# PE's attention stage: a loop over two steps in place of fifteen written-out steps

## The chip, the cores and the metric

The kernel runs on one core of one Trainium2 chip. The metric is device time in microseconds (us) of one execution. The program has its own instruction stream for each engine: PE (TensorE), ACT (ScalarE), DVE (VectorE), POOL (GpSimd) and SP (SyncE, which here issues all DMAs). The streams meet only in semaphores.

## The reference

A transformer block on x of shape 32 x 256 x 128 in fp32: attention with a local window, then a mixture of experts, each with its layer norm ahead and its residual behind.

```python
x = x + attention(layernorm(x), w_in, b_in, w_out, b_out)   # 16 heads of 8; key j seen by query i if i-128 <= j <= i
x = x + ffn(layernorm(x), ...)                              # 16 experts of width 64, 4 groups, top 2 groups, top 4 experts
# attention: softmax(q k^T / sqrt(8), masked) v, then the output projection
# ffn: sigmoid scores + bias choose; y = sum over the 4 chosen of weight * down(silu(gate x) * (up x)); plus a shared expert
```

## The kernel before

The 8192 tokens go through in STEPS = 16 steps of 512 tokens, twice: first the attention stage over all steps, with its result x1 kept in a scratch tensor of the chip's memory, then the FFN stage over all steps.

*The attention stage* is a software pipeline. In step c each engine prepares tokens of step c (projection of q and k, splitting them in a high and a low half, row maxima of the scores for the softmax) and attends for step c - 1. On PE this is `body` (line 1391). It calls, interleaved by hand in this order: `scores(i, 0)`, `project_qk`, `scores(i, 1)`, the last part of `project_v`, then `score_maxima(i, 0..7)`, `attend(i, 0..3)` and the remaining `scores`, with `transpose_att`, `transpose_attn` and `project_att` (the way from attention's output to the output projection) twice, and the transposition and three parts of `project_v` for the next step. Its last calls are `transpose_attn(i, 1)`, `project_v(i.next(), 2)` and `project_att(i, 1)`; then the next step opens with `scores(i, 0)`. DVE reduces what `score_maxima` puts in ps_max (`chunk_maxima`, line 880), and PE may write the next maxima only when that is done (`max_free`, line 1276).

*The order of work* on each engine is its program's order. Every helper waits for semaphores by count: a step object `Step(j, c)` gives the count that a wait needs (`count`, `lag`, lines 30 to 37). With `j` None the count is a constant. With `j` a loop's counter it is an expression of that counter, which the engine has to work out and hold in a register:

```python
def count(self, per_step, n):
    fixed = self.c * per_step + n
    return fixed if self.j is None else self.j * (2 * per_step) + fixed
```

*Loops.* `steps` (line 332) runs a stage: `first` once, then a loop on the engine, `Fori(0, 7)`, over two bodies (an odd and an even step, because buffers alternate), then the body of step 15, then `last`. POOL, ACT and DVE use `steps` for both stages, PE for the FFN stage alone (line 1603), SP has loops of its own of this kind. PE's attention stage is written out: lines 1567 to 1570 call `first`, fifteen bodies and `last`, in which the weights of the FFN stage are transposed too. The FFN stage's body on PE is `ffn_body` (line 1582); it ends with nine groups of matmuls into ps_c (`down`, line 1513) and some transposes.

Of the kernel before, what the change touches and what calls it, by code (L numbers as in the profile page):

```python
# [49 lines left out]
def build_block(nc, x, w_in, b_in, w_out, b_out, gate_w, e_bias, gate_proj, up_proj, down_proj,  # L50
# [6 lines left out]
    STEPS = B * S // TOK  # L57
# [32 lines left out]
    with ctx:  # L90
# [241 lines left out]
        def steps(engine, first, body, last):  # L332

            first(Step(None, 0))
            n = (STEPS - 2) // 2
            with engine.Fori(0, n) as j:
                body(Step(j, 1))
                body(Step(j, 2))
            body(Step(None, STEPS - 1))
            last(Step(None, STEPS))  # L340
# [883 lines left out]
        def _(pe):  # L1224
            mm = nc.tensor.matmul

            def transpose_x(i):
                pe.wait_ge(xhat_ready, i.count(1, 1))
                if i.begun:
                    pe.wait_ge(vdiag_ready, i.count(1, 0))  # L1230
                for t in range(NT):
                    last = nc.tensor.transpose(ps_a[:, t * P:(t + 1) * P], xhat[:, t, :], ident[:, :])
                last.then_inc(xtr_done, 1)

            def project_qk(i):
                pe.wait_ge(xT_ready, i.count(1, 1))
                pe.wait_ge(x1_ready, i.lag(2, 0))
                for n, dst in enumerate((ps_b, ps_c)):
                    mm(dst[:, :], wT[:, n, :], xT[:, :], start=True, stop=True).then_inc(qk_done, 1)

            def project_v(i, part):

                pe.wait_ge(xT_ready, i.count(1, 1))
                wv = wT[:, 2, :].rearrange("p (g c d) -> p c g d", g=G, c=C)
                for n in range(part * NB // 2, (part + 1) * NB // 2):
                    for c in range(C):
                        last = mm(ps_a[32 * c:32 * c + 32, n * 32:(n + 1) * 32].rearrange("p (g d) -> p g d", g=G),
                                  xT[:, n * KB:(n + 1) * KB], wv[:, c], start=True, stop=True,
                                  tile_position=(0, 32 * c))
                if part == 3:  # L1250
                    last.then_inc(v_done, 1)
# [17 lines left out]
            def score_maxima(i, u):  # L1269

                b, pair, h = u // 4, (u // 2) % 2, u % 2
                if u == 0:
                    pe.wait_ge(qdiag_ready, i.count(1, 1))
                    pe.wait_ge(high_ready, i.count(2, 2))
                if i.begun or u > 0:
                    pe.wait_ge(max_free, i.count(16, 2 * u))
                windows = []
                for k, n in enumerate(KEY_BANKS[h]):
                    _, at, key0, width = KEYWIN[n]
                    for m in range(2):  # L1280
                        g = 2 * pair + m
                        rows = slice(32 * g, 32 * g + 32)
                        mm(ps_max[m][:, at:at + width], qdiag[rows, b * NB + n, :, :].rearrange("p c k -> p (c k)"),  # L1283
                           hl[rows, 0, 1, b * S + key0:b * S + key0 + width],
                           start=(k == 0), stop=False, skip_group_check=True, tile_position=(32 * g, 0))
                    if width == WIN and windows and windows[-1][3]:
                        windows[-1][2] += 1
                    else:
                        windows.append([at, width, 1, width == WIN and n >= 4, True])
                for w, window in enumerate(windows):  # L1290
                    for m in range(2):
                        g = 2 * pair + m
                        last = masks(ps_max, m, [window], slice(32 * g, 32 * g + 32), (32 * g, 0))
                        if w == len(windows) - 1:
                            last.then_inc(max_full, 1)
# [56 lines left out]
            def transpose_attn(i, b):  # L1352
                pe.wait_ge(att_ready, i.lag(2, b + 1))
                pe.wait_ge(x1_ready, i.lag(2, b))
                for t in range(2):
                    last = nc.tensor.transpose(ps_c[:, t * P:(t + 1) * P], att[:, t, :], ident[:, :])
                last.then_inc(attn_tr_done, 1)
# [13 lines left out]
            for n in range(4):  # L1371
                last = nc.tensor.transpose(ps_b[:, n * P:(n + 1) * P], wraw[:, n, :], ident[:, :])
# [6 lines left out]
            def first(i):  # L1379
                project_qk(i)  # L1380
                for part in range(4):
                    project_v(i, part)
                pe.wait_ge(consts_ready, 1)
                for s in range(8):
                    score_maxima(i, s)
                transpose_x(i.next())
                for part in range(3):
                    project_v(i.next(), part)
                pe.wait_ge(cvec_ready, 1)

            def body(i):
                prep = not (i.j is None and i.c >= STEPS)
                more = not (i.j is None and i.c + 1 >= STEPS)
                scores(i, 0)
                if prep:
                    project_qk(i)
                scores(i, 1)
                if prep:
                    project_v(i, 3)
                    score_maxima(i, 0)  # L1400
                attend(i, 0)
                scores(i, 2)
                if prep:
                    score_maxima(i, 1)
                scores(i, 3)
                if prep:
                    score_maxima(i, 2)
                attend(i, 1)
                if prep:
                    score_maxima(i, 3)  # L1410
                scores(i, 4)
                transpose_att(i, 0)
                scores(i, 5)
                if prep:
                    score_maxima(i, 4)
                transpose_attn(i, 0)
                attend(i, 2)
                if prep:
                    score_maxima(i, 5)
                scores(i, 6)  # L1420
                project_att(i, 0)
                scores(i, 7)
                if prep and more:
                    transpose_x(i.next())
                if prep:
                    score_maxima(i, 6)
                attend(i, 3)
                if prep and more:
                    project_v(i.next(), 0)
                transpose_att(i, 1)  # L1430
                if prep and more:
                    project_v(i.next(), 1)
                if prep:
                    score_maxima(i, 7)
                transpose_attn(i, 1)
                if prep and more:
                    project_v(i.next(), 2)
                project_att(i, 1)
# [91 lines left out]
            def last(i):  # L1530

                pe.wait_ge(ffn_loaded, 16 * 8)
                pe.wait_ge(identb_ready, 1)
                pe.wait_ge(max_free, 16 * STEPS)
                transpose_x1(Step(None, 0))
                scores(i, 0)
                transpose_weight(0)
                transpose_weight(1)
                scores(i, 1)
                attend(i, 0)  # L1540
                pe.wait_ge(fw_low, 1)
                route(Step(None, 0))
                transpose_weight(2)
                scores(i, 2)
                transpose_weight(3)
                scores(i, 3)
                attend(i, 1)
                scores(i, 4)
                transpose_att(i, 0)
                transpose_weight(4)  # L1550
                scores(i, 5)
                transpose_attn(i, 0)
                transpose_weight(5)
                attend(i, 2)
                scores(i, 6)
                transpose_weight(6)
                project_att(i, 0)
                scores(i, 7)
                transpose_weight(7)
                attend(i, 3)  # L1560
                transpose_weight(8)
                transpose_att(i, 1)
                transpose_attn(i, 1)
                project_att(i, 1)
                transpose_x1(Step(None, 1))

            first(Step(None, 0))
            for c in range(1, STEPS):
                body(Step(None, c))
            last(Step(None, STEPS))  # L1570


            pe.wait_ge(x1_ready, 2 * STEPS + CREDIT)
# [55 lines left out]
```

## Time and profile before

| what | value |
|---|---|
| runs of the kernel | 865.29, 873.18, 877.13 us; median 873.18 |
| the profiled execution | 865.29 us, its span 863.6 us |
| mean granted TensorE clock | 0.974 |
| PE busy | 790.6 us, 92% of the span |
| DVE / ACT / POOL busy | 640.7 / 407.8 / 173.6 us |

The span runs from the first to the last instruction. PE is the matmuls, PEld the weight loads, which overlap them; every matmul has its load, and a fp32 matmul shows as two records. The attention steps 1 to 14 lie between about 47 and 415 us, the FFN loop between about 474 and 812 us. A clock of 1.00 is 2.4 GHz, 0.50 is 1.2 GHz. In a waits row "issue" is time in which the engine waited for nothing that the profile shows. The DMA queues called "instruction" (q8, q14) bring the engines' programs.

### The profile page before, as it was taken

The numbers are of one execution on the slowest core, as the hardware profiler recorded it, in microseconds if no ns is written. First come the engines' busy times: TensorE is split into PE (matmuls) and PEld (weight loads), VectorE is DVE, ScalarE is ACT, GpSimd is POOL, SyncE is SP. The second block draws the span as 40 slices with busy tenths as digits, with TensorE's granted clock in tenths as the row PEclk, the third lists the DMA queues.
The fourth block names the chain that finished last, engine by engine and source line by source line (L and its number), as shares of the span: only waits on it lengthen the run. The fifth ranks groups of instructions, "written<-read, shape, count | busy, mean of one in ns | idle before, by whom it ended". The sixth has DMA issues, their size and how long they took to land.

```text
span 863.6 us, 26233 instructions
## 1 busy us (share of the span) xinstructions
PE 790.6 (92%) x9682; PEld 584.5 (68%) x9713; DVE 640.7 (74%) x2037; ACT 407.8 (47%) x765; POOL 173.6 (20%) x290
## 2 busy tenths in 40 slices
PE   3399999999999999999986999999999999999998
PEld 2277787777788777887775666666666666666654
DVE  6867887786877878778754787777777787777764
ACT  2266776766766666667654223333322233332321
POOL 7412202122101222012210221221122221221100
PEclk9599999999999999999998999999999999999999
DMA  4222122232112221232201011111110011110000
GB/s 127 66 77 82 48 71 71 89 89 82 47 52 88 89 87 42 52 89 89 89 15 53 9 38 36 36 36 36 36 36 5 32 36 36 36 36 24 24 13 13
DMA packets 53311, 45.71 MB, mean 53 GB/s; under 512 B 10976, under 2 KB 42992, under 8 KB 53232
## 3 DMA queue, kind: packets, MB, share of 16 engines
q1 hardware_dynamic: 53232, 44.50, 17.1%
q8 instruction: 68, 1.11, 0.6%
q14 instruction: 11, 0.09, 0.0%
HBM read 27.44 MB, written 17.04 MB: 52 GB/s over the span
## 4 chain that ended last, share of the span: by engine, by line
PE 71%; DVE 12%; DMA 5%; ACT 5%; issue 4%; SPq 2%; POOL 0%; DVEq 0%; ACTq 0%; POOLq 0%
PE ps_c L1518 13%; PE ps_att L1334 9%; PE ps_max L1500 5%; PE ps_max L1502 4%; PE ps_sc L1311 4%; PE ps_max L1501 4%; PE ps_sc L1501 3%; PE ps_sc L1502 3%; PE ps_sc L1500 3%; PE ps_max L1283 3%; PE ps_att L1510 3%; DVE chunkmax L885 3%; DMA qk_scratch<-hl 2%; DMA kstack<-qk_scratch 2%; PE ps_c L1520 2%
## 5 line engine op out<-in xcount | busy, mean ns | idle before, releaser
L775 ACT ACTIVATE kdiag<-ps_max 128x512 f32<-128x512 f32 x144 | 86.0, 598 | 223.2 <-PE ps_max L1502 184.0
L885 DVE TENSOR_REDUCE chunkmax<-ps_max 128x16 f32<-128x512 f32 (+1 forms) x256 | 155.3, 648 | 43.5 <-PE ps_max L1265 42.9
L688 ACT ACTIVATE probs<-ps_sc 128x512 f32<-128x512 f32 (+1 forms) x256 | 131.9, 568 | 53.8 <-PE ps_sc L1265 53.7
L1334 PE MATMUL ps_att<-probs,vdiag 128*64 128x160 f32 (+4 forms) x2048 | 126.5, 278 | 3.7 <-ACT probs L688 2.7
L1334 PEld LDWEIGHTS ps_att<-probs,vdiag 128*64 128x64 f32 x2048 | 118.7, 141 | 12.7 <-ACT probs L688 9.5
L1518 PE MATMUL ps_c<-kdiag,wd 128*128 128x512 f32 x256 | 125.4, 592 | 0.0
L1113 DVE TENSOR_TENSOR kdiag<-kdiag,ps_sc 128x512 f32<-128x512 f32 x128 | 87.3, 682 | 12.0 <-PE ps_sc L1502 8.2
L1121 DVE TENSOR_TENSOR kdiag<-kdiag,ps_att 128x512 f32<-128x512 f32 x128 | 87.2, 682 | 10.7 <-PE ps_att L1510 4.1
L1311 PE MATMUL ps_sc<-qstack,kdiag 128*128 128x160 f16 (+4 forms) x1024 | 93.2, 218 | 1.0 <-ACT probs L688 0.8
L1283 PE MATMUL ps_max<-hl,qdiag 32*128 32x160 f16 (+4 forms) x1024 | 50.8, 220 | 37.7 <-DVE chunkmax L885 31.4
L1311 PEld LDWEIGHTS ps_sc<-qstack,kdiag 128*128 128x128 f16 x1024 | 66.9, 97 | 18.9 <-issue 8.6
L1500 PE MATMUL ps_max<-xh,whigh 128*128 128x512 f32 x144 | 78.8, 547 | 0.1
L676 ACT ACTIVATE kdiag<-kstack,stackrow 128x512 f16<-128x512 f16 x96 | 64.1, 722 | 18.2 <-DMA kstack<-qk_scratch 18.2
L559 POOL TENSOR_TENSOR xres<-xin,cvec 128x512 f32<-128x512 f32 x16 | 20.6, 1286 | 238.6 <-DVE x L931 236.7
L1265 PE MATMUL ps_sc<-edges,repeat 128*128 128x32 bf16 (+2 forms) x768 | 66.4, 191 | 0.0
L1283 PEld LDWEIGHTS ps_max<-hl,qdiag 32*128 32x128 f16 x1024 | 32.6, 95 | 48.5 <-DVE chunkmax L885 35.6
L533 POOL TENSOR_TENSOR veps<-meanvar,eps 128x4 f32<-128x4 f32 x32 | 7.6, 238 | 283.6 <-DVE meanvar L848 283.4
L1518 PEld LDWEIGHTS ps_c<-kdiag,wd 128*128 128x128 f32 x256 | 48.3, 189 | 23.7 <-issue 11.5
L1502 PE MATMUL ps_max<-xh,wlow 128*128 128x512 f32 x144 | 57.2, 397 | 0.0
L1501 PE MATMUL ps_max<-xl,whigh 128*128 128x512 f32 x144 | 56.6, 393 | 0.0
L1135 DVE TENSOR_TENSOR result<-ps_b,xres 128x512 f32<-128x512 f32 x16 | 11.1, 691 | 55.6 <-PE ps_b L1527 55.6
L1501 PE MATMUL ps_sc<-xl,whigh 128*128 128x512 f32 x128 | 51.0, 399 | 0.0
(153 smaller groups left out, 1389.9 us busy)
## 6 DMA issues: line engine op xcount, KB each, us to landing
qk_scratch<-hl SPq DMA_DIRECT2D x32, 256.0 KB, 3.8
qstack<-qk_scratch SPq DMA_DIRECT2D x48, 128.0 KB, 2.8
kstack<-qk_scratch SPq DMA_DIRECT2D x48, 128.0 KB, 3.0
xin<-in_L_attn_x_dram SPq DMA_DIRECT2D x16, 256.0 KB, 4.4
x_scratch<-x SPq DMA_DIRECT2D x16, 256.0 KB, 4.3
xin<-x_scratch SPq DMA_DIRECT2D x16, 256.0 KB, 2.8
xres<-x_scratch SPq DMA_DIRECT2D x16, 256.0 KB, 2.7
out_dram<-result SPq DMA_DIRECT2D x16, 256.0 KB, 2.2
```

The lines of the kernel that those rows point to most:

```text
L688: nc.scalar.activation(probs[s % 4][:, at:at + BANK_COLS[h]], ps_sc[h][:, 0:BANK_COLS[h]], ACT.Exp, scale=SCALE).then_inc(probs_ready, 1)
L775: nc.scalar.activation(silu[slot][rows, :], ps_max[slot][rows, :], ACT.Silu).then_inc(silu_ready, 1)
L885: nc.vector.tensor_reduce(chunkmax[:, 2 * pair + m, at:at + CHUNKS[h]], ps_max[m][:, 0:BANK_COLS[h]].rearrange("p (n k) -> p n k", k=KB), ...
L1113: tt(gated[slot][:, :], silu[slot][:, :], ps_sc[slot][:, :], ALU.mult).then_inc(gated_ready, 1)
L1121: tt(inter[p % 3][:, :], gated[(k.parity + p) % 2][:, :], ps_att[:, :], ALU.mult).then_inc(inter_ready, 1)
L1283: mm(ps_max[m][:, at:at + width], qdiag[rows, b * NB + n, :, :].rearrange("p c k -> p (c k)"), hl[rows, 0, 1, b * S + key0:b * S + key0 + ...
L1311: mm(ps_sc[h][:, at:at + width], kdiag[p][:, g, b * NB + m, :, :].rearrange("p c k -> p (c k)"), qstack[p][:, g, b * S + q0:b * S + q0 + w ...
L1334: last = mm(ps_att[64 * gi:64 * gi + 64, gp * S + q0:gp * S + q0 + width], vdiag[p][:, (b * NB + m) * G + g, :], probs[(2 * u + gi) % 4][: ...
L1500: mm(bank[slot][:, :], whigh[:, n, :], xh[q][:, :], start=True, stop=False)
L1501: mm(bank[slot][:, :], whigh[:, n, :], xl[q][:, :], start=False, stop=False)
L1502: last = mm(bank[slot][:, :], wlow[:, n, :], xh[q][:, :], start=False, stop=True)
L1518: last = mm(ps_c[:, :], wd[:, p, :], inter[p % 3][:, :], start=(p == 0), stop=False)
```

## The change

The fifteen written-out bodies of PE's attention stage become a call of `steps`: `first`, a loop of seven passes over the bodies of steps 1 + 2j and 2 + 2j, the body of step 15, and `last`. The bodies are the same functions, called with `Step(j, 1)` and `Step(j, 2)` in the loop.

```diff
-            first(Step(None, 0))
-            for c in range(1, STEPS):
-                body(Step(None, c))
-            last(Step(None, STEPS))
+            steps(pe, first, body, last)
```

`steps`, which is unchanged:

```python
def steps(engine, first, body, last):
    first(Step(None, 0))
    n = (STEPS - 2) // 2
    with engine.Fori(0, n) as j:
        body(Step(j, 1))
        body(Step(j, 2))
    body(Step(None, STEPS - 1))
    last(Step(None, STEPS))
```

## Rows read from the trace of the kernel before

**Rows 1.** The page of the profile: the span, the busy engines, the chain by engine
```profile
span 863.6 us, 26233 instructions
...
PE 790.6 (92%) x9682; PEld 584.5 (68%) x9713; DVE 640.7 (74%) x2037; ACT 407.8 (47%) x765; POOL 173.6 (20%) x290
...
PE 71%; DVE 12%; DMA 5%; ACT 5%; issue 4%; SPq 2%; POOL 0%; DVEq 0%; ACTq 0%; POOLq 0%
```

**Rows 2.** The windows view: one attention step, and two steps of the FFN loop
```profile
core 0: us, PE busy (x) PEld busy (x) DVE busy (x) ACT busy (x) POOL busy (x), PEclk, DMA share, GB/s
...
73.00:98.80 25.80, 23.91 (x509) 20.28 (x509) 20.48 (x63) 17.78 (x34) 4.60 (x6) 1.00 0.25 76
...
500.00:548.70 48.70, 48.65 (x192) 30.71 (x195) 36.80 (x129) 14.50 (x28) 10.46 (x20) 1.00 0.11 33
```

**Rows 3.** The waits view, 47 to 415 us: engine, line, releaser, total, times, longest
```profile
PE ps_max L1283 <- DVE chunkmax L885: 16.8, 28, 0.7
...
PEld ps_sc L1311 <- issue: 8.0, 28, 0.3
PEld ps_c L1239 <- issue: 7.0, 28, 0.5
```

**Rows 4.** The timeline of PEld around the end of a step
```profile
70.10 0.20 PEld L1356 LDWEIGHTS ps_c<-ident,att 128*128 128x128 f32 x2 [0.23 <-DVE att L922]
...
71.44 0.35 PEld L1311 LDWEIGHTS ps_sc<-qstack,kdiag 128*128 128x128 f16 x4
```

**Rows 5.** The timeline of PE in the same stretch and after it
```profile
71.55 0.39 PE L1311 MATMUL ps_sc<-qstack,kdiag 128*128 128x160 f16 x4
...
81.03 0.40 PE L1283 MATMUL ps_max<-hl,qdiag 32*128 32x160 f16 x8 [0.51 <-DVE chunkmax L885]
```

**Rows 6.** The DMA view, 47 to 415 us
```profile
q8 instruction: 56, 0.92, 1.1%
...
xin<-in_L_attn_x_dram SPq DMA_DIRECT2D x13, 256.0 KB, 4.5
...
max_scratch<-rowmaxT SPq DMA_DIRECT2D x27, 8.0 KB, 1.4
```

**Rows 7.** The DMA view, 500 to 800 us: all queues that it lists
```profile
q1 hardware_dynamic: 9927, 9.68, 10.3%
q14 instruction: 2, 0.02, 0.0%
```

**Rows 8.** The chain in order of time: start, duration, what
```profile
98.13 1.09 PE ps_b L1239 x2
...
123.82 1.09 PE ps_b L1239 x2
...
201.52 1.09 PE ps_b L1239 x2
...
228.74 1.09 PE ps_b L1239 x2
...
540.56 2.58 PE ps_c L1518 x6
...
564.84 2.58 PE ps_c L1518 x6
...
589.26 2.58 PE ps_c L1518 x6
```

**Rows 9.** The waits view of PEld, 500 to 800 us
```profile
PEld ps_max L1500 <- issue: 16.2, 52, 0.3
```

**Rows 10.** The timeline of PE in a step in which the clock falls
```profile
205.15 1.90 PE L1334 MATMUL ps_att<-probs,vdiag 128*64 128x160 f32 x32
...
210.16 0.40 PE L1283 MATMUL ps_max<-hl,qdiag 32*128 32x160 f16 x8 [0.51 <-DVE chunkmax L885]
...
210.60 3.13 PE L1334 MATMUL ps_att<-probs,vdiag 128*64 128x160 f32 x32
```

**Rows 11.** The windows view in the same step
```profile
212.00:214.00 2.00, 2.00 (x30) 1.89 (x28) 0.00 (x0) 0.23 (x1) 0.00 (x0) 0.50 0.77 242
```

## The prediction

> **What bounds the kernel now.** I read the page first: PE is busy for 92% of the span, against 74% for DVE, and the chain that ended last lies on PE for 71% [rows 1]. Then the table of stretches. An attention step (73 to 98.8 us) holds about 509 matmuls and as many weight loads; PE is busy for 23.9 of 25.8 us, DVE for 20.5, ACT for 17.8 [rows 2]. The waits of the attention stage say what is left: of the 2 us that PE idles in a step, 1.2 us are two waits for DVE's chunk maxima, 16.8 us in 14 steps [rows 3]. So for the fourteen steps that are to be rolled, PE's own stream sets the pace. What PE loses at a step's start is not made up later, because what follows (the q and k projection, then the splits on ACT and DVE, then the maxima) hangs on PE's order. The timeline around a step's end shows how tight it is: the transposes of att begin at 70.10 us, and after them, project_v and project_att the next step's first scores load at 71.44 us and multiply at 71.55 us [rows 4, 5].
>
> PE is also the engine with by far the longest program. During the attention stage (47 to 415 us, 14 steps) the instruction queue q8 brought 56 packets, 0.92 MB: 16.4 KB each, four per step [rows 6]. With the matmul counts this can only be PE's stream. Between 500 and 800 us, where PE runs its FFN loop, q8 brought nothing at all; its row is missing [rows 7]. That loop was executed six times over in this stretch from code already there.
>
> **The change part by part.** (1) It removes 12 of the 14 written-out bodies: steps 1 to 14 become seven passes of a loop over two bodies, with six jumps back. No matmul, no order and no wait is removed; step 15 and the last part stay written out. PE's busy time stays. (2) It adds six jumps back. (3) It makes the waits of these steps compare with a value worked out from the loop's counter, not with a constant. By the code a body has 56 waits: scores 20, score_maxima 10, attend 7, transpose_att 5, transpose_attn 4, project_v 4, project_qk, project_att and transpose_x 2 each. The other engines' programs do not change.
>
> *A jump back, if the code is still there.* The FFN loop prices it. The groups of six ps_c matmuls at a step's end start at 540.56, 564.84 and 589.26 us: 24.28 us apart for the pair inside one pass, 24.42 us for the pair with the jump between them [rows 8]. A jump costs 0.14 us, six of them 0.8 us.
>
> *A jump back, if the code is gone.* No row shows it. The FFN loop's two steps are 192 matmuls and 195 loads [rows 2], 0.38 of one attention step's 1018, so about 1.5 transfers or 25 KB. The new loop is two steps: eight transfers, 131 KB, and somewhat more with the counter arithmetic. What the trace shows held is a fifth of that. I take it that the head of the loop is gone by the time of the jump and must be fetched, with little to cover the fetch. The straight stream must be fetched ahead, or PE would show a gap at each of its four packets a step; that a jump is seen ahead too, nothing in the trace says.
> The price by the nearest rows: a q8 packet took 1.1% of 16 engines over 368 us, so 0.011 x 16 x 368 / 56 = 1.2 us of one engine; the smallest transfer, 8 KB of rowmaxT, lands 1.4 us after its issue, nearly all of it fixed [rows 6]. Together about 2.5 us. Of that some is hidden: the sequencer cannot pass the transposes of att before att is ready (70.10 us) and has then a part of project_v and project_att to issue, while the load for the next scores begins at 71.44 us [rows 4]; I estimate a lead of 0.5 us at the jump. Net 2.0 us, six times: 12.0 us. Bounds: 0 from below (the FFN loop's price), from above the 4.5 us of a 256 KB load of x [rows 6], 27 us.
> Behind the stalled stream stand scores(0), the projection and all else of PE; ACT waits for it in exps(0) and high_part, DVE in low_part, SP in the store of the split, whose loads feed the next step. None of them has work that could go ahead, so the stall passes through whole.
>
> A rule of the Trainium skill bears on this, and it speaks against the change. Its page "Runtime: NRT & Kernel Launch", section "Instruction fetch mechanics", says that a taken branch whose target is outside the code held on the engine forces a fetch before execution can go on; "Advanced Engine Details and Errata", section "ISA Cache", gives TensorE 128 KB in lines of 16 KB. By that figure eight lines are held; the FFN loop fits, as the trace shows [rows 7], and a loop of more than eight does not, so the sum would be as I make it. If TensorE had only the two lines that the first page calls its window, the FFN loop's two blocks and the one fetched ahead would not fit together, and the empty q8 speaks against that.
>
> *The waits with a computed value.* Each needs at most one register addition on PE's sequencer; many share one. In the FFN loop, where waits are of this kind, PEld idles for issue before L1500 for 16.2 us in 52 cases, 0.31 us each [rows 9]; in attention, with constants, before L1311 for 8.0 in 28, 0.29 us [rows 3]. The difference, 0.02 us for a pair of waits, gives 56 x 0.01 = 0.6 us a step if nothing hides it, and 0 if the queue in front of the array hides all, as it does in the FFN stage: there PE is busy 48.65 of 48.70 us [rows 2]. In attention instructions come five times as dense, so the queue is often short, but the 1.2 us of waits for chunk maxima swallow what falls ahead of them. I take half, 0.3 us, for 14 steps: 4.2 us. Bounds 0 and, at twice the price with nothing hidden, 16 us.
>
> *The clock.* In four of the 14 steps PE's clock falls to the lower level for a while: the attend at 205.15 us takes 1.90 us, the one at 210.60 us 3.13 us, [rows 10], with 0.50 granted at 212 to 214 us [rows 11]. Just ahead of it PE had waited 0.51 us for chunk maxima [rows 10], but the same wait of 0.51 us stands in a step that keeps the clock (81.03 us) [rows 5]. The step is then 228.74 - 201.52 = 27.2 us long, not 123.82 - 98.13 = 25.7: 1.5 us a time [rows 8]. A further idle stretch of 2 us at six places will bring some more falls, and moves where the others come: I take two more, 3.1 us; bounds -6 (all four gone) and +9 (one at each jump).
>
> Sum against the profiled execution: 0.8 + 12.0 + 4.2 + 3.1 = 20.1 us, on 865.3 us (span 863.6 and 1.7 outside it) [rows 1]: 885.4. This execution is the lowest of the three shown; the median, 873.2, lies 7.9 us above it, which would be five more falls of the clock. On the median the forecast is 893.3 us, rounded to 893, 2.3% more. About 2% is what a measurement of this kernel can tell from no change.
>
> **The rivals.** *The loop stays on the engine* (0.24). For it: the FFN loop does, with no packet in 300 us [rows 7]. Against: this one is over five times as long. It decides if nine or more transfers' worth are held. Then 0.8 + 4.2 = 5.0 us: 878, not slower by what can be measured. With fewer falls of the clock as well it could end at 868.
> *Two fetches or a slow one at each jump* (0.14): the loop's head lies near the end of a block, so that the next block is wanted before it is there, or the fetch queues behind the stores at a step's end. 6 x 4.5 = 27, with 4.2 and 3.1: 34 us, 907. Against it: blocks last 25.8 / 4 = 6.4 us, so only a head in a block's last third does it.
> *PE's sequencer becomes the bound* (0.12): PE issues 1018 instructions and more in 25.8 us, 25 ns each, and PEld shows "issue" as what it waited for at 56 places in 14 steps, four in a step, on two lines alone [rows 3], so the queue does run short. With 16 us for the waits, and 12.0, 0.8 and 3.1: 32 us, 905.
> *The clock alone* (0.03): the loop held, the waits hidden and the falls gone: 873.9 less up to 14 us, 860 to 868; below that lies "faster" by over 2% only at the very end.
>
> **How the numbers follow.** The forecast case has 0.47, at 893 with a spread of its own from 882 to 903 (one transfer more or less exposed, falls of the clock 0 to 6). From 872 to 913 the range takes in all but the ends of the rivals. Over 890.6 lie more than half of the forecast case and nearly all of the second and third rival, 0.27 + 0.13 + 0.11 = 0.51; within 2% lie 0.46; faster 0.03.
>
> **What would show it.** Right: q8 has about eight to nine packets per pass also in the loop, that is some 56 to 70 in the attention stage; at six places, once in two steps, before the scores that open a body, PE idles some 2 us for "issue" or the sequencer, with nothing before the other body of the pass. Wrong: q8 silent after the first pass (held), or gaps of 4 us and more, or none but a step that is longer everywhere, with "issue" rows of PEld grown beyond 0.3 us (waits). The steps of one pass would be as in [rows 8], 25.7 us and 0.3 more; a number of low-clock steps other than about six shifts the total by 1.5 us each. The FFN stage keeps its 24.3 us a step; if it moved, I have overlooked something.

## The result and the profile after

| | before | after |
|---|---|---|
| median | 872.72 us | 896.75 us |
| profiled execution's span | 863.6 us | 892.1 us |
| mean granted clock | 0.974 | 0.958 |

The ratio is 1.029, 95% interval 1.021 to 1.036: slower. The page of the changed kernel, to be read against [rows 1]:

```profile
span 892.1 us, 26601 instructions
...
PE 802.1 (90%) x9713; PEld 589.8 (66%) x9713; DVE 640.4 (72%) x2037; ACT 408.1 (46%) x765; POOL 173.3 (19%) x290
...
q8 instruction: 80, 1.31, 0.6%
...
PE 76%; DVE 11%; issue 6%; ACT 4%; DMA 2%; SPq 0%; POOL 0%; DVEq 0%; ACTq 0%; POOLq 0%
```

The kernel before has 68 packets of q8 on its page:

```profile
q8 instruction: 68, 1.11, 0.6%
```

PE's share falls to 90% while the span grows by 28.5 us, and q8 brings 80 packets where it brought 68: a shorter program is fetched more often. The waits view, 47 to 430 us, against [rows 3]:

```profile
PEld ps_sc L1311 <- issue: 35.0, 34, 4.2
PE ps_sc L1311 <- issue: 22.9, 6, 4.0
...
PE ps_max L1283 <- DVE chunkmax L885: 12.2, 24, 0.6
...
PEld ps_c L1239 <- issue: 10.6, 28, 0.5
...
PE ps_max L1283 <- DVE qdiag L862: 2.5, 8, 0.3
```

The second line is new. PE idled 22.9 us in six waits before scores, and nothing in the profile released it; six is the number of jumps back. The waits for chunk maxima fell by 4.6 us, and 2.5 us of waits for DVE's qdiag came in their place. One of the six in the timeline of PE (the step's end, against [rows 5]):

```profile
97.54 0.71 PE L1362 MATMUL ps_c<-wT,attTn 128*128 128x128 f32 x4
101.76 0.60 PE L1311 MATMUL ps_sc<-qstack,kdiag 128*128 128x160 f16 x4 [3.51 <-issue]
```

project_att ends at 98.25 us, and the first scores of the next pass start 3.51 us later. The view of line 336, the line of the loop in `steps`, shows the jump back itself on PE's sequencer (PEldq). It gives the duration in ns as least, median and most, then the start of the first and the last. First this one jump, 95 to 103 us; then all six, 47 to 430 us; last the seven of the FFN loop of the kernel before, 47 to 860 us.

```profile
L336 PEldq COMPARE_BRANCH  x1: 3601/3601/3601, 97.7 to 97.7; - x1
```

```profile
L336 PEldq COMPARE_BRANCH  x6: 3601/3980/4147, 97.7 to 383.6; - x6
```

```profile
L336 PEldq COMPARE_BRANCH  x7: 83/215/238, 520.6 to 812.7; - x7
```

The jump takes 3.6 to 4.1 us where the FFN loop's takes at most 0.2. It begins at 97.7 us, 0.6 us before the array has finished project_att.

The chain in order of time shows where the idle stretches lie: the q projections stand 30.0 us apart over a jump and 26.7 us apart inside the next pass, where [rows 8] have 25.7; the first one after the jump takes 1.89 us and not 1.09.

```profile
73.08 1.09 PE ps_b L1239 x2
...
103.06 1.89 PE ps_b L1239 x2
...
129.71 1.08 PE ps_b L1239 x2
```

The table of stretches has the clock: 0.89 of full speed over the stretch that opens with a jump, 1.00 over the one before it, and 0.50 just behind the jump.

```profile
73.00:98.80 25.80, 23.29 (x498) 19.60 (x494) 20.45 (x64) 17.68 (x33) 4.57 (x6) 1.00 0.25 76
98.80:130.00 31.20, 27.39 (x523) 22.63 (x524) 20.84 (x68) 18.38 (x35) 4.94 (x6) 0.89 0.21 63
101.76:106.00 4.24, 4.24 (x18) 2.43 (x19) 0.29 (x2) 1.74 (x3) 0.00 (x0) 0.50 0.18 68
```

The DMA view from one jump to the next, 98.7 to 155.1 us, has ten packets of q8 for a pass of two steps; [rows 6] have 56 for fourteen steps, eight for two. Two more at each of six jumps are the twelve that the pages differ by.

```profile
q8 instruction: 10, 0.16, 1.4%
```

And for one jump alone, 98.7 to 98.9 us; a packet of q8 came at 97.1 us, and between 97.3 and 98.7 us the view lists none (of any queue):

```profile
q8 instruction: 1, 0.02, 35.3%
```

So the fetch for the jump starts at about 98.8 us, 1.1 us after the jump was reached and 0.5 us after project_att has ended, and PE multiplies again at 101.76 us, 3.0 us later. This jump is the shortest of the six. At the other five the packet itself takes longer, 1.4 to 1.8 us in place of 1.1, and from its start to the next matmul it is 3.3 to 3.6 us. In all six, 1.3 to 1.5 us pass from the packet's end to the end of the jump, and 0.5 us more to the next load.

The windows view over the fourteen steps, from the q projection of step 1 to that of step 15, divides the cost; first before, then after:

```profile
46.23:414.55 368.32, 341.28 (x7114) 289.63 (x7113) 285.53 (x863) 248.79 (x463) 62.67 (x70) 0.98 0.24 73
```

```profile
46.58:442.04 395.46, 350.23 (x7113) 293.12 (x7113) 285.17 (x863) 249.33 (x463) 62.70 (x70) 0.95 0.23 68
```

The steps take 27.1 of the 28.5 us more. For the same matmuls PE is busy 9.0 us longer, at a clock of 0.95 where it was 0.98: the clock is low for a while after each of the six jumps and once more (at 196 to 199 us), where the kernel before has four such stretches. PE's idle time grows by 18.2 us (27.0 to 45.2): the 22.9 us at the jumps, less 4.7 us of other waits. The profiled execution before is the fastest of its four, so these 28.5 us are more than the 25 us that the ratio gives. The FFN stage is as it was: its steps stand 24.3 to 24.4 us apart.

```profile
544.67 2.58 PE ps_c L1518 x6
...
569.05 2.58 PE ps_c L1518 x6
```

### The profile page after: what moved, and what is told of

Same layout as the page of the kernel before. It is cut to its first block, busy times and chain, and to the rows that moved or that the text cites. A ratio compares the mean times of both kernels' runs of the same rounds, so it can differ in the third digit from the quotient of the medians.

```text
span 892.1 us, 26601 instructions
## 1 busy us (share of the span) xinstructions
PE 802.1 (90%) x9713; PEld 589.8 (66%) x9713; DVE 640.4 (72%) x2037; ACT 408.1 (46%) x765; POOL 173.3 (19%) x290
## 4 chain that ended last, share of the span: by engine, by line
PE 76%; DVE 11%; issue 6%; ACT 4%; DMA 2%; SPq 0%; POOL 0%; DVEq 0%; ACTq 0%; POOLq 0%
PE ps_c L1518 12%; PE ps_att L1334 10%; PE ps_sc L1311 5%; PE ps_max L1500 4%; PE ps_max L1502 4%; PE ps_max L1501 4%; PE ps_att L1510 4%; PE ps_max L1283 4%; PE ps_sc L1501 3%; PE ps_sc L1502 3%; PE ps_sc L1500 3%; DVE chunkmax L885 3%; PE ps_b L1239 2%; PE ps_c L1362 2%; PE ps_b L1348 2%
## 5 line engine op out<-in xcount | busy, mean ns | idle before, releaser
L1334 PE MATMUL ps_att<-probs,vdiag 128*64 128x160 f32 (+4 forms) x2048 | 122.6, 273 | 3.3 <-ACT probs L688 3.1
L1334 PEld LDWEIGHTS ps_att<-probs,vdiag 128*64 128x64 f32 x2048 | 115.3, 138 | 11.1 <-ACT probs L688 7.3
L1311 PE MATMUL ps_sc<-qstack,kdiag 128*128 128x160 f16 (+4 forms) x1024 | 97.1, 223 | 23.4 <-issue 22.9
L1311 PEld LDWEIGHTS ps_sc<-qstack,kdiag 128*128 128x128 f16 x1024 | 69.3, 100 | 45.7 <-issue 35.9
```

The costliest lines, as they stand in the source:

```text
L1311: mm(ps_sc[h][:, at:at + width], kdiag[p][:, g, b * NB + m, :, :].rearrange("p c k -> p (c k)"), qstack[p][:, g, b * S + q0:b * S + q0 + w ...
L1334: last = mm(ps_att[64 * gi:64 * gi + 64, gp * S + q0:gp * S + q0 + width], vdiag[p][:, (b * NB + m) * G + g, :], probs[(2 * u + gi) % 4][: ...
```

## The experiments

Three theories had to be told apart. *Fetch*: PE holds a limited stretch of code, the loop is longer, and its head is fetched anew when the jump is taken. *Jump*: leaving the straight line is dear in this dense stream, whatever is held. *Waits*: the computed values are dear. The counts of instructions are those of the compiled program. A fetch block is one packet of q8, 16 KB, and holds 256 instructions: the fourteen written-out steps of 1018 matmuls and loads each and some register operations came in 56 packets [rows 2, 6]. The loop of the change has 2104 instructions, 8.2 blocks.

**e4_computed: the waits alone.** Written out, but with a register counted up.

```diff
-            steps(pe, first, body, last)
+            first(Step(None, 0))
+            k = nc.alloc_registers("pe_pass", engines=[pe.engine])
+            nc.regs_mov(k, 0)
+            for n in range((STEPS - 2) // 2):
+                j = nc.snap(k, min_val=0, max_val=6)
+                body(Step(j, 1))
+                body(Step(j, 2))
+                nc.regs_alu(k, k, 1, op=ALU.add)
+            body(Step(None, STEPS - 1))
+            last(Step(None, STEPS))
```

> Written out like the kernel before, but the waits of steps 1 to 14 compare with values computed from a register that is counted up; no jump. It has the computed waits of the change without its loop. Theory of the fetch at the jump: 0 to 4 us more than before, no idle stretch of 3 us, ratio 1.00 to 1.005. Rival of the dear waits: most of the 28 us of the change, ratio 1.02 to 1.03. My own sum had 4.2 us for this term, ratio 1.005.

Measured: ratio 0.998, interval 0.994 to 1.001; 868.2 us. In the waits of this stage PEld's idle time for issue before scores is what it was in [rows 3], and PE has no row of "issue".

```profile
PE ps_max L1283 <- DVE chunkmax L885: 17.2, 30, 0.7
...
PEld ps_sc L1311 <- issue: 8.6, 30, 0.3
...
PE ps_max L1283 <- DVE qdiag L862: 4.2, 14, 0.3
```

Some 320 register operations more (26556 instructions on its page, 26233 in [rows 1]) cost nothing that can be measured as time. The last line is new in this stage, 0.3 us of PE's idle time in each step before its first maxima, and it does not show in the median. The theory of the waits is out.

**e5_four: a third of the jumps.** Four bodies to a pass, so two jumps back, with computed waits in 12 steps.

```diff
-            steps(pe, first, body, last)
+            first(Step(None, 0))
+            with pe.Fori(0, 3) as j:
+                for c in range(1, 5):
+                    body(Step(2 * j, c))
+            for c in range(13, STEPS):
+                body(Step(None, c))
+            last(Step(None, STEPS))
```

> A loop of three passes over four bodies (steps 1 to 12), steps 13 to 15 written out: two jumps back where the change has six, and computed waits in 12 of its 14 steps. If the jumps carry the cost, two gaps of 3.5 to 3.9 us on PE and a third of the change's 24 to 28 us: 8 to 10 us, ratio 1.01. If the computed waits carry it, 12/14 of the cost stays: ratio 1.024.

Measured: ratio 1.010 (1.005 to 1.015), 878.4 us; two waits, 7.2 us (47 to 430 us).

```profile
PE ps_sc L1311 <- issue: 7.2, 2, 3.8
```

A third of the jumps, a third of the cost. This holds for *fetch* and *jump* alike.

**e2_loop_cut3, e2_flat_cut3, e3_loop_cut1: the loop's length.** Parts of the v projection are left out of `body` for all its steps: parts 0 to 2 (the loop falls to 1720 instructions, 6.7 blocks), or part 0 alone (1976, 7.7 blocks). e2_flat_cut3 is the written-out kernel with the larger cut.

```diff
-                if prep and more:
-                    project_v(i.next(), 0)
...
-                if prep and more:
-                    project_v(i.next(), 1)
...
-                if prep and more:
-                    project_v(i.next(), 2)
```

> The changed kernel without parts 0 to 2 of project_v in steps 1 to 14 (three quarters of the v projection are left out, so the time is lower by what they took): 192 instructions less per step, the loop 1720 instead of 2104, 6.7 blocks of 256. Theory (PE holds a limited stretch of code, and 8.2 blocks are too many): if eight blocks are held, the loop stays, q8 is silent after the first pass, no gap over 0.3 us at the jumps, and the time is within 3 us of the written-out kernel with the same cut (e2_flat_cut3). Rival (a jump costs the same whatever its distance; or fewer than seven blocks are held): gaps of 3.5 us at six places as in the change, and 20 to 28 us more than e2_flat_cut3.

> The kernel before with the same three quarters of the v projection left out, written out: the base for e2_loop_cut3. PE loses 1.2 to 1.6 us of work a step, part of which DVE's chunk maxima take back as waits: 10 to 20 us below the kernel before, 853 to 863 us. No gap at any step's start.

> The changed kernel without part 0 of project_v in steps 1 to 14 (a quarter of the v projection left out): the loop has 1976 instructions, 7.7 blocks, so it lies in eight, and the block fetched ahead at its end is a ninth. If eight blocks are held and the ninth pushes out the first: gaps at the six jumps as in the change, 887 to 896 us. If a loop of up to eight blocks stays: no gaps, 860 to 870 us. This run only places the limit.

Measured: e2_loop_cut3 874.8 us and e2_flat_cut3 873.2, ratios to the kernel before 1.003 (0.998 to 1.007) and 0.999 (0.994 to 1.003); e3_loop_cut1 891.2 us, ratio 1.023 (1.014 to 1.031). The waits view of e2_loop_cut3 has no row of PE with "issue" from 47 to 430 us; the one of e3_loop_cut1 has the old six:

```profile
PE ps_sc L1311 <- issue: 20.6, 6, 3.7
```

And q8 in the DMA view from 100 to 400 us: not listed for e2_loop_cut3, whose first line is q1's, and 47 packets for e3_loop_cut1.

```profile
q1 hardware_dynamic: 23857, 20.61, 22.7%
...
qk_scratch<-hl SPq DMA_DIRECT2D x23, 256.0 KB, 2.1
```

The same view of e3_loop_cut1:

```profile
q8 instruction: 47, 0.77, 1.0%
```

The jump itself, 47 to 430 us, in e2_loop_cut3:

```profile
L336 PEldq COMPARE_BRANCH  x7: 76/208/235, 97.4 to 421.2; - x7
```

This decides between *fetch* and *jump*. The same jumps take 0.2 us and cost nothing that can be measured when the loop is 6.7 blocks long, and leave 3.4 us of idle time each at 7.7. A loop in seven blocks stays; one in eight does not. That the block fetched ahead at its end is the ninth that pushes out the first agrees with the packets, nine for a pass of e3_loop_cut1 and ten for one of the change; no run has a loop between 6.7 and 7.7 blocks.

The flat kernel was expected at 853 to 863 us and was not faster than the kernel before, although PE has 1344 matmuls less than in [rows 1]. Its page:

```profile
PE 786.2 (90%) x8338; PEld 578.0 (66%) x8369; DVE 639.6 (73%) x2037; ACT 408.2 (47%) x765; POOL 173.4 (20%) x290
```

The clock does not explain it: over its ten executions the mean granted clock is 0.960, and over the nineteen of the kernel before in the same series 0.962. A step at full clock shows what does, 317.20 to 342.88 us, from one q projection to the next, in the windows view and in PE's waits:

```profile
317.20:342.88 25.68, 22.67 (x414) 19.24 (x413) 20.40 (x64) 17.88 (x34) 4.57 (x6) 1.00 0.24 75
```

```profile
PE ps_b L1348 <- ACT attT L694: 0.7, 1, 0.7
PE ps_c L1356 <- DVE att L922: 0.5, 1, 0.5
PE ps_c L1362 <- ACT attTn L699: 0.5, 1, 0.5
```

The step is as long as the 25.7 us of [rows 8], with 1.2 us less of work on PE. In the kernel before, the same stretch (98.13 to 123.82 us) has of these three waits only the first, with 0.3 us. At a step's end attention's output goes from PE to ACT, back to PE, to DVE, to PE, to ACT and to PE again, and the three parts of the v projection had only filled PE's waiting time on this path. Work taken out there came back as waits. So the pair is to be read within itself.

**e7_head: the head late in a block.**

```diff
+            with nc.Fori(0, (STEPS - 2) // 2, engines=[pe.engine], head_slot={pe.engine: 224}) as j:
```

Two bodies, step 15 and `last` follow as in `steps`; so in the next three kernels.

> The changed kernel with the loop's head put at slot 224 of the 256 of a fetch block, so that the first block holds only 32 instructions of the pass. If a block is fetched only when the one ahead of it is entered, the next block is wanted at once after the jump and each jump costs a second wait of 2 to 4 us: ratio 1.045 to 1.06 and 10 to 11 packets a pass. If the fetch after a jump brings several blocks at once, or the cost is not in fetching: ratio 1.028 as in the change.

Measured: ratio 1.043 (1.036 to 1.050), 907.5 us. The timeline has the second wait, inside the first scores:

```profile
103.10 0.61 PE L1311 MATMUL ps_sc<-qstack,kdiag 128*128 128x160 f16 x4 [3.19 <-issue]
...
105.88 0.19 PE L1265 MATMUL ps_sc<-edges,repeat 128*128 128x32 bf16 x1 [1.51 <-issue]
```

One block is fetched per jump, and the next only once the first is entered. The second wait was expected at 2 to 4 us and is 1.5 us, so the ratio lies just below the 1.045 that I had as the least. This was my rival of two fetches (907 us), and it comes true only if the head is put there.

**e1_hint: the jump told ahead.** The loop gets one instruction at the head of each pass that names the jump at its end.

```diff
+            with nc.Fori(0, (STEPS - 2) // 2, engines=[pe.engine], hint_back_edge=True) as j:
```

> The changed kernel with one instruction more at the head of each pass, which tells PE's sequencer of the jump at the pass's end, so that the target can be fetched ahead. Theory (the loop's head is no longer on the engine and is fetched only when the jump is taken): the six idle stretches of 3.5 to 3.8 us before the scores that open a pass go, q8 still brings about nine to ten packets a pass, and the time returns to that of the kernel before, 866 to 880 us, ratio 1.00 to 1.01. Rival (the jump itself drains PE's queue, whatever is fetched) or rival (the computed waits are dear): unchanged, ratio 1.028.

Measured: ratio 1.012 (1.005 to 1.019), 880.3 us, 16 us less than the change and 9 more than before in the same series. I had expected the gaps to go, and they did not; the ratio lies just above my range. Six waits are left, of 2.0 us each:

```profile
PE ps_sc L1311 <- issue: 11.8, 6, 2.1
```

The DMA view, 97.1 to 97.3 us, shows the packet; from 97.4 to 100.5 us it lists none:

```profile
q8 instruction: 1, 0.02, 35.4%
```

The timeline of PE around it:

```profile
97.68 0.71 PE L1362 MATMUL ps_c<-wT,attTn 128*128 128x128 f32 x4
100.49 0.39 PE L1311 MATMUL ps_sc<-qstack,kdiag 128*128 128x160 f16 x4 [2.09 <-issue]
```

The jump (line 1568 here), 95 to 105 us:

```profile
L1568 PEldq COMPARE_BRANCH  x1: 2084/2084/2084, 97.8 to 97.8; - x1
```

No packet comes at the jump any more. The change had one at 97.1 us too, and then a second for the jump; here a pass has nine packets in place of ten. Taken together this says that the packet at 97.2 us brings the loop's head, where the change fetched the block that follows the loop. The jump begins at 97.8 us all the same, and ends 1.5 us after the packet has landed; over the six it is 1.3 to 1.5 us, as in the change. That is a new theory for what is left: the lead of the hinted fetch is too short.

**e8_hint_slot and e9_slot: more lead.** The head at slot 100, so that the last block holds more of the pass, with the hint and without it.

```diff
+            with nc.Fori(0, (STEPS - 2) // 2, engines=[pe.engine], hint_back_edge=True, head_slot={pe.engine: 100}) as j:
```

> The kernel of e1_hint with the loop's head at slot 100 of a fetch block, so that the first block of the pass holds 156 instructions and the last one 157 (with the head at slot 0, as the packets of e1_hint suggest, the last one holds 57). In e1_hint the fetch of the head began 1.6 us earlier than without the hint and the gap shrank by 1.4 us. Theory (the hinted fetch begins when the last block is entered; from its start to PE's next matmul it takes 3 us, and what is not covered is the gap): with 100 instructions, some 2.5 us, more lead the gaps vanish or fall below 0.3 us; 12 us less than e1_hint, 866 to 872 us, ratio 0.995 to 1.003. Rival (what is left in e1_hint is the price of a taken jump out of the held code, with or without a fetch ahead): gaps of 2.1 us and ratio 1.012 as in e1_hint.

> The same head at slot 100 without the hint. Theory: the head is still fetched only when the jump is taken, so the six gaps of 3.5 us stay, and the second block has time to come, as in the change: ratio 1.025 to 1.03. If the place of the head alone made the gain of e8_hint_slot: a ratio near 1.00.

Measured: e8_hint_slot ratio 1.002 (0.998 to 1.005), 871.7 us; e9_slot 1.030 (1.021 to 1.038), 896.9 us. The waits view of e8_hint_slot:

```profile
PE ps_sc L1311 <- issue: 5.1, 6, 1.2
```

And of e9_slot:

```profile
PE ps_sc L1311 <- issue: 20.5, 6, 3.8
```

The slot alone gives nothing, the hint with it gives back all that can be measured. The gaps did not go below 0.3 us, though; 0.85 us are left. The DMA view, 98.1 to 98.3 us, and the timeline say why. The packet:

```profile
q8 instruction: 1, 0.02, 30.7%
```

The timeline of PE, 98 to 104 us:

```profile
99.60 0.71 PE L1362 MATMUL ps_c<-wT,attTn 128*128 128x128 f32 x4
101.20 0.40 PE L1311 MATMUL ps_sc<-qstack,kdiag 128*128 128x160 f16 x4 [0.90 <-issue]
```

3.0 us from the packet to the matmul, as at the first jump of the change. project_att ended at 100.31 us, so 2.1 us of the 3.0 were covered and 0.9 not. In e1_hint the packet starts 1.2 us before project_att's end and here 2.1: the 100 instructions gave 0.9 us more lead and not the 2.5 that I had reckoned. Why so little is not shown.

**e6_rotated: the jump behind attend.** `body` is cut in two after `attend(i, 1)`, and the pass begins there.

```diff
+            first(Step(None, 0))
+            body_a(Step(None, 1))
+            with pe.Fori(0, (STEPS - 2) // 2) as j:
+                body_b(Step(j, 1))
+                body_a(Step(j, 2))
+                body_b(Step(j, 2))
+                body_a(Step(j, 3))
+            body_b(Step(None, STEPS - 1))
+            last(Step(None, STEPS))
```

> All the work, and the loop of the change, but turned: the pass begins after attend(i, 1) instead of at scores(i, 0), so that the jump follows 64 instructions of attend (1.8 us of PE's time already issued). Theory (the fetch begins when the sequencer reaches the jump, and what is queued in front of the array goes on): the gap at each jump falls from 3.5 to some 2 us, the chunk maxima wait of about 0.5 us falls inside it, and the whole costs 10 to 16 us less than the change: ratio 1.010 to 1.018. If the queue were drained before the fetch begins: ratio 1.028 as before.

Measured: ratio 1.031 (1.024 to 1.039), 898.6 us: nothing gained, my expectation missed. The timeline of PE:

```profile
106.94 1.90 PE L1334 MATMUL ps_att<-probs,vdiag 128*64 128x160 f32 x32
112.28 0.56 PE L1283 MATMUL ps_max<-hl,qdiag 32*128 32x160 f16 x8 [3.45 <-issue]
```

The DMA view from 109.5 to 109.7 us:

```profile
q8 instruction: 1, 0.02, 30.4%
```

The jump (line 1577), 105 to 115 us:

```profile
L1577 PEldq COMPARE_BRANCH  x1: 4197/4197/4197, 107.9 to 107.9; - x1
```

The attend ends at 108.84 us. The sequencer reaches the jump at 107.9 us, 0.9 us ahead of that where it is 0.6 us in the change: further, but not by the whole 1.9 us of the attend, as my expectation took for granted. And the packet starts only at about 109.6 us, 1.7 us after the jump; over the six it is 1.1 to 2.0 us, where the change has 0.9 to 1.1. So what the jump gained in lead its fetch lost. Why the fetch starts later there, no run tells. The rival in my expectation, a queue that is drained before the fetch begins, has the time right. Its reason fits the packets badly: they start at no fixed time after the attend's end, but 0.0 to 1.0 us after it.

## Why the prediction was right, and where it was off

The forecast was 893 us on the median, with 872 to 913 and slower by over 2% as the likeliest; measured were 896.75 us and a ratio of 1.029.

*The loop's head is gone at the jump*: right, and shown by e2_loop_cut3 against e3_loop_cut1, by the packets, and by the hint. The first rival, a loop that stays, was true of the loop of 6.7 blocks, and a fifth of this one, which was all that the trace of before showed, was a weak argument. The Trainium skill ("Advanced Engine Details and Errata", "ISA Cache") has 128 KB for TensorE, and by that figure the trace agrees: seven blocks and the one ahead stay, eight and one ahead do not. The Trainium skill ("Runtime: NRT & Kernel Launch", "Instruction fetch mechanics") has a taken branch out of the held code wait for its fetch: the trace agrees, with 3.8 us of idle time each. Where that page of the Trainium skill says that only two lines are held, the measurement decides: on PE a loop of 6.7 blocks ran from 100 to 400 us without a packet.

*The price of a jump* was the mis-sized term: 2.0 us net, measured 3.8 (22.9 us in six). I had built it from a packet's 1.2 us and a small store's 1.4 us, less a lead of 0.5 us. The lead was right: the jump begins 0.6 us before the array is through. The price was not 2.5 us but 4.1 to 4.6: about 1.0 us from the jump to the packet's start, 1.1 to 1.8 for the packet, and then the way after the data have landed, 1.3 to 1.5 us to the end of the jump and 0.5 us to the next load, for which my sum had nothing. My sign for "right" was an idle stretch of some 2 us and my sign for "wrong" one of 4 us and more; the six, 3.5 to 4.0 us, lie nearer the second. The packets of a pass are ten, not eight or nine.

*The stall passes through whole*: not quite. PE's other waits in the fourteen steps fell by 4.7 us. Whether the stall or the lower clock behind it gave them back, no run separates. And that PE's own stream sets the pace holds for most of a step but not for its end, where e2_flat_cut3 shows a path through ACT and DVE; the jump lies behind that path.

*The computed waits*: 4.2 us forecast, bounds 0 and 16; measured -5 to +1 us. The end of the range that I had from the FFN stage, nothing, was the right one; the half between was caution without a row. The 0.3 us of idle time a step that e4_computed shows did not reach the time.

*The clock*: I had two falls more, 3.1 us, and +9 as the bound for one at each jump. One at each jump is what came: PE is busy for 9.0 us more in the fourteen steps. The clock is low for the first matmuls of each pass, and the first q projection takes 1.89 us instead of 1.09. In exchange there is one such stretch elsewhere where [rows 10] belong to one of four. Part of the 9.0 us can be the choice of the execution: the one profiled before is the fastest of its four.

*The jump in itself*, 0.14 us from the FFN loop, agrees with the 0.2 us that a jump to held code takes, and with the pair with the large cut: 874.8 against 873.2 us, 1.6 us for six jumps, within their intervals.

The sum was 20.1 us: 12.0 for the fetches, 0.8 for the jumps, 4.2 for the waits, 3.1 for the clock. Between the two profiled executions it was 28.5 us, of it 27.1 in the fourteen steps: 22.9 idle at the jumps, 9.0 of slower matmuls, 4.7 less of other waits. By the ratio the whole is 25 us. That the forecast of the median came within 4 us is in part luck: two terms were too small, by 10 and 6 us, and the 4.2 us for waits and the 4.7 us given back made up for more than half of that. (The sum of the second rival leaves out its own 0.8 us; nothing hangs on it.)

## What to carry to other kernels

Before an engine's written-out steps are put in a loop, count the instructions of a pass and compare with what the engine holds: here a loop of 6.7 blocks of 256 on PE was free, and one of 7.7 or 8.2 cost a hole of 3.4 to 3.8 us and a low clock at each jump. If the loop must be longer, tell the jump ahead and place the head so that neither the first nor the last block holds little of the pass: 32 instructions in the first cost a second wait of 1.5 us (e7_head), 57 in the last left 2.0 us of the hole (e1_hint), and 156 in the first and 157 in the last left 0.85 us (e8_hint_slot). What has to be covered is the 3.0 to 3.6 us from the fetch's start to the next matmul. In the profile the signs are an "issue" wait once per pass at the loop's first instruction, a jump that takes microseconds in the view of the loop's line, and an instruction queue that keeps bringing packets while a loop runs. And before work is taken off the busiest engine, look whether it only fills that engine's waits.

## What the runs showed of the hardware that I had not expected

After a fetch has landed, the jump ends only 1.3 to 1.5 us later, and PE's next load comes another 0.5 us on (change: packet from 98.8 us, 1.1 us long, matmul at 101.76). The time from landing to the jump's end is the same with the hint, where the packet had landed before the jump or shortly after its start (e8_hint_slot, e1_hint). With 64 instructions of attend in front of it the jump was reached 0.9 us ahead of the array, against 0.6 us with a short project_att, and its fetch began 1.7 us after it, against 1.1 us. And 1344 matmuls less did not make the written-out kernel faster (873.2 us against 872.4), at a mean clock that hardly differs (0.960 against 0.962): a step at full clock kept its 25.7 us.
